# Attention tiles of 4 heads x 32 queries by 128 keys in place of 2 heads x 64 queries by 160 keys

**Profiler page.** The page is one execution under the profiler, slowest core; times in us unless marked ns, Lnnn a source line. Parts: engine busy times, 40 slices in busy tenths (PEclk is TensorE's granted clock), DMA queues, the critical chain, the costliest instruction groups (busy, mean ns, idle before and its releaser), DMA issues.

```text
span 934.0 us, 19280 instructions
## 1 busy us (share of the span) xinstructions
PE 828.6 (89%) x6298; PEld 720.8 (77%) x6298; DVE 707.9 (76%) x1493; ACT 581.8 (62%) x1297; POOL 505.4 (54%) x555
## 2 busy tenths in 40 slices
PE   4688999899889998899898998899988999979866
PEld 3566787699767977789776997679877898769866
DVE  5777788887788677887688767887778877886644
ACT  3665676766767666676566667676666766765432
POOL 2464336755567554685467555665546845665320
PEclk9989999999999999999999999999999999999869
DMA  6110300000100101000100001001010011000100
GB/s 174 46 49 1 98 24 1 1 25 20 58 1 1 42 2 58 1 12 31 59 1 1 24 20 58 1 1 36 7 58 1 2 40 35 1 1 2 42 4 23
DMA packets 22703, 24.83 MB, mean 27 GB/s; under 512 B 5056, under 2 KB 20048, under 8 KB 22624
## 3 DMA queue, kind: packets, MB, share of 16 engines
q1 hardware_dynamic: 22624, 23.65, 8.3%
HBM read 19.45 MB, written 4.19 MB: 25 GB/s over the span
## 4 chain that ended last, share of the span: by engine, by line
PE 54%; DVE 21%; ACT 14%; issue 8%; POOL 1%; DVEq 1%; DMA 0%; ACTq 0%; POOLq 0%; SPq 0%
PE ring L520 34%; PE ps_s L471 8%; PE ps_t L483 3%; ACT turned L731 3%; DVE nmax L833 3%; ACT scratch L773 3%; ACT prob L705 3%; DVE qrot L957 2%; ACT turned L730 2%; PE ps_s L468 2%; DVE kwin L982 2%; DVE straight L941 2%; DVE st L880 2%; ACT p_h L712 1%; DVE p_l L839 1%
## 5 line engine op out<-in xcount | busy, mean ns | idle before, releaser
L1152 POOL TENSOR_TENSOR turned<-turned,cs 128x512 f32<-128x512 f32 x160 | 207.9, 1303 | 85.2 <-ACT turned L731 85.0
L712 ACT ACTIVATE p_h<-ps_t 128x640 f16<-128x640 f32 x128 | 89.8, 702 | 149.0 <-PE ps_t L487 148.9
L471 PE MATMUL ps_s<-kwin,qrot 128*128 128x160 f32 x1024 | 182.5, 305 | 0.0
L705 ACT ACTIVATE prob<-ps_s,nmax 128x160 f32<-128x160 f32 x512 | 159.4, 396 | 34.8 <-DVE nmax L833 32.2
L941 DVE TENSOR_TENSOR straight<-ring,cs 128x512 f32<-128x512 f32 x160 | 110.1, 688 | 81.8 <-ACT turned L731 80.8
L471 PEld LDWEIGHTS ps_s<-kwin,qrot 128*128 128x128 f32 x1024 | 158.0, 195 | 5.3
L730 ACT ACTIVATE turned<-ring 64x512 f32<-64x512 f32 x160 | 95.0, 594 | 106.0 <-PE ring L520 85.2
L1195 POOL COPY pfront<-prob 128x128 f32<-128x128 f32 x128 | 50.1, 391 | 135.2 <-ACT prob L705 134.9
L839 DVE SCALAR_TENSOR_TENSOR p_l<-ps_t,p_h 128x640 f16<-128x640 f32 x128 | 105.0, 820 | 20.8 <-ACT p_h L712 20.1
L833 DVE TENSOR_REDUCE nmax<-ps_s 128x4 f32<-128x640 f32 x128 | 104.3, 815 | 15.3 <-PE ps_s L471 15.3
L520 PE MATMUL ring<-xt_h,wq_h 128*128 128x512 f32 x256 | 110.7, 433 | 4.8 <-DVE wq_l L919 4.5
(11 more groups left out here) (135 smaller groups left out, 2069.2 us busy)
## 6 DMA issues: line engine op xcount, KB each, us to landing
xa<-in_L_attn_x SPq DMA_DIRECT2D x8, 512.0 KB, 4.2
cs<-in_tables SPq DMA_DIRECT2D x8, 512.0 KB, 3.3
scratch<-in_L_attn_x SPq DMA_DIRECT2D x8, 512.0 KB, 5.0
out<-scratch SPq DMA_DIRECT2D x16, 256.0 KB, 3.1
scratch<-in_L_attn_wq SPq DMA_DIRECT2D x4, 512.0 KB, 6.0
m<-in_mask SPq DMA_DIRECT2D x8, 160.0 KB, 3.2
scratch<-in_L_ffn_w_up_q SPq DMA_DIRECT2D x1, 1024.0 KB, 5.7
scratch<-in_L_ffn_w_down_q SPq DMA_DIRECT2D x1, 1024.0 KB, 5.0
```

The costliest lines, as they stand in the source:

```text
L471: mm = pe.matmul(ps_s[:, bb, pr * KEYS:(pr + 1) * KEYS], qrot[:, g % 2, blk, 2 * pr:2 * pr + 2, :].rearrange("p r q -> p (r q)"), kwin[:, ...
L705: e = nc.scalar.activation(prob[:, k, :], ps_s[:, k // 2, (k % 2) * KEYS:(k % 2 + 1) * KEYS], ACT.Exp, bias=nmax[:, n % 2, k:k + 1])
L712: nc.scalar.activation(p_hl[0][:, m % 2, :], ps_t[:, 0:5 * P], ACT.Copy, scale=PSCALE).then_inc(ph_done, 1)
L1152: G.tensor_tensor(turned[:, n % 2, :], turned[:, n % 2, :], cs[:, 1, :], ALU.mult).then_inc(sin_done, 1)
```

**Old kernel.**

| | before |
|---|---|
| device time, median of 3 | 932.15 us (932.05 to 932.81) |
| span of the profiled execution | 934.0 us |
| TensorE matmuls, busy | 828.6 us (89%) |
| TensorE weight loads, busy (overlaps matmuls) | 720.8 us (77%) |
| VectorE, busy | 707.9 us (76%) |
| ScalarE, busy | 581.8 us (62%) |
| GpSimd, busy | 505.4 us (54%) |
| chain that ended last: TensorE / VectorE / ScalarE | 54% / 21% / 14% |

**Task.**

```python
# 16 query heads, 4 key/value heads (4 query heads share one), DQK = 128, DV = 16
band = (j <= i) & (j > i - 64)            # 64 keys up to the query's own
front_ok = (j < 32) & (j <= i - 64)       # and the first 32 keys of the sequence
mask = where(band | front_ok, 0, -inf)
q, k = rope(x @ wq), rope(x @ wk)
v = x @ wv
attn = softmax(q @ k.T / sqrt(128) + mask)
out = (attn @ v) @ wo
x = x + layernorm(out)
x = x + layernorm(ffn(layernorm(x)))      # 256 -> 1024 -> 256, relu, 4-bit weights with a rank-16 term
```

**Patch.** A tile holds all 4 heads of a group by 32 queries, and its keys are 96 of the band and the 32 front ones: 128 in all. A set has 4 tiles of 128 x 128, so that the scores of a set fill one PSUM bank; two banks alternate. The front tile with its gather, its transpose and its product is gone. The rotated keys are written once, in order, to `krot`, and the values once to `vnat`; DMAs on the sync engine's queue spread both into overlapping windows (`kwin`, now for two groups in turn, and `vwin`). The normalised heads come out with heads in the partitions, and eight DMAs a chunk move them to where the output projection wants them. The rotation is done in place in `qrot` and `krot`, two more of its sums are on GpSimd, and the jobs are spread anew over the slots. The loop's body holds two chunks.

```diff
-KEYS = 2 * WIN + FRONT
-SLOTS = NG * BLK // 2
+QB = 32
+BLK = CH // QB
+KEYS = WIN + QB + FRONT
+SETBLK = P // QB
+SLOTS = NG * BLK // SETBLK
...
-    4: [(LAST, ("wo", 0)), (LAST, ("wo", 1)), (NOW, rope("k", 2))],
-    5: [(NOW, rope("q", 2, 3))],
+    5: [(NOW, rope("q", 2, 2)), (NOW, rope("k", 2))],
...
-        ps_s = ctx.enter_context(nc.psum_tensor("ps_s", [P, 2, 512], F32))
-        ps_t = ctx.enter_context(nc.psum_tensor("ps_t", [P, 1024], F32))
+        ps_s = [ctx.enter_context(nc.psum_tensor(f"ps_s{b}", [P, SETBLK, KEYS], F32)) for b in range(2)]
+        ps_t = ctx.enter_context(nc.psum_tensor("ps_t", [P, 4 * P], F32))
+        ps_v = ctx.enter_context(nc.psum_tensor("ps_v", [P, 4 * VP], F32))
...
+            def key_windows(c, g, half):
+                held(sp, rot_done, count(c, NOW, "rope", ROPE_AT[("k", g)]))
...
+                own = krot[:, g, 0:WIN + QB]
+                sp.dma_start(kwin[:, g % 2, :, 0:WIN + QB],
+                             bass.AP(own.tensor, own.offset, [own.ap[0], [QB, BLK], [1, WIN + QB]])
+                             ).then_inc(k_window[g], 16)
+                front = krot[:, g, WIN:WIN + FRONT] if half == 0 else kfr[:, g, :]
+                sp.dma_start(kwin[:, g % 2, :, WIN + QB:KEYS], front.unsqueeze(1).broadcast_to([P, BLK, FRONT])
+                             ).then_inc(k_window[g], 16)
...
+            def move_heads(c, part=None):
+                held(sp, o_done, c * NG + (NG + (part or 0)))
...
+                for r in range(REP):
+                    for half in range(2):
+                        at = (r % 2) * 64 + half * QB
+                        sp.dma_start(o2[at:at + QB, w0:w1, (r // 2) * 64:(r // 2 + 1) * 64],
+                                     oall[r * QB:(r + 1) * QB, 2 * w0 + half:2 * w1:2, :]
+                                     ).then_inc(o_turned_late if part else o_turned, 16)
...
-            def scores(c, n, body):
+            def scores(c, n, body, half):
                 g, s = divmod(n, NG)
                 if s == 0:
-                    pe.wait_ge(k_step, c * (4 * NG) + 4 * g + 4)
+                    pe.wait_ge(k_window[g], c * 32 + 32)
...
-                if body != FIRST or n:
-                    pe.wait_ge(exp_done, sets(c, n - 1))
+                if body != FIRST or n >= 2:
+                    pe.wait_ge(exp_done, sets(c, n - 2))
...
-                for bb in range(2):
-                    blk = 2 * s + bb
-                    mask = m01[:, bb, :] if s == 0 else m2[:, :]
-                    pe.matmul(ps_s[:, bb, 0:2 * KEYS], id16[:, :], mask, start=True, stop=False,
+                    pe.matmul(to[:, :, :].rearrange("p k (a h q) -> p k a h q", a=2, h=2)[:, :, :, 0, :], id16[:, :],
+                              mband[:, :, :].unsqueeze(1).broadcast_to([P, SETBLK, 2, QB]), start=True, stop=False,
                               skip_group_check=True)
-                    for pr in range(2):
-                        mm = pe.matmul(ps_s[:, bb, pr * KEYS:(pr + 1) * KEYS],
-                                       qrot[:, g % 2, blk, 2 * pr:2 * pr + 2, :].rearrange("p r q -> p (r q)"),
-                                       kwin[:, g, blk, :],
-                                       start=False, stop=True, skip_group_check=True)
+                for k in range(SETBLK):
+                    blk = SETBLK * s + k
+                    mm = pe.matmul(to[:, k, :], qrot[:, g % 2, blk, :, :].rearrange("p r q -> p (r q)"),
+                                   kwin[:, g % 2, blk, :], start=False, stop=True, skip_group_check=True)
...
                 for k in range(4):
-                    pe.transpose(ps_t[:, k * P:(k + 1) * P], prob[:, k, 0:P], id32[:, :])
-                pe.wait_ge(pf_done, sets(c, m))
-                if body != FIRST or m >= 2:
-                    pe.wait_ge(os_done, sets(c, m - 2))
-                pe.transpose(ps_t[:, 4 * P:5 * P], pfront[:, :], id32[:, :]).then_inc(t_done, 1)
+                    e = pe.transpose(ps_t[:, k * P:(k + 1) * P], prob[:, k, :], id32[:, :])
+                e.then_inc(t_done, 1)
...
-                diag = vdiag[:, 0, g, :]
-                pe.matmul(ps_v, ph[:, 4 * P:5 * P], diag, start=True, stop=False,
-                          skip_group_check=True)
-                pe.matmul(ps_v.rearrange("p (k n) -> p k n", n=VP)[:, :, 0:lo], pl[:, 4 * P:5 * P],
-                          diag.rearrange("p (k n) -> p k n", n=VP)[:, :, 0:lo], start=False, stop=False,
-                          skip_group_check=True)
...
                 elif kind == "ot":
-                    pe.wait_ge(o_done, c * NG + (label + 1) * NG + (n if isinstance(c, int) and c == NC else 0))
+                    pe.wait_ge(o_turned, c * 128 + (label + 1) * 128)
...
-            def gather_front(c, n):
...
-                G.tensor_copy(pfront[:, :].rearrange("p (k n) -> p k n", k=4), prob[:, :, P:KEYS]
-                              ).then_inc(pf_done, 1)
```

More of the change, by code:

```diff
@@ L166, in build @@
         turned = sb("turned", [P, 2, CH])
[L167 to L177, removed]
+        qrot = sb("qrot", [P, 2, BLK, REP, QB])
+        krot = sb("krot", [P, NG, WIN + CH])
+        kfr = sb("kfr", [P, NG, FRONT])
+        kwin = sb("kwin", [P, 2, BLK, KEYS])
+        vnat = sb("vnat", [P, 5, NG * VP], BF16)
+        vwin = sb("vwin", [P, BLK, NG * VP], BF16)
         nmax = sb("nmax", [P, 2, 4])
         prob = sb("prob", [P, 4, KEYS])
-        pfront = sb("pfront", [P, 4 * FRONT])
-        p_hl = [sb(f"p_{p}", [P, 2, 5 * P], F16) for p in "hl"]
+        p_hl = [sb(f"p_{p}", [P, 2, 4 * P], F16) for p in "hl"]
         osum = sb("osum", [P, 4, 4, DV + 1])
         rsum = sb("rsum", [P, 16])
-        oall = sb("oall", [P, BLK, P])
+        oall = sb("oall", [P, BLK, NG * DV])
+        o2 = sb("o2", [P, CH // WIN, P])
         ot_hl = [sb(f"ot_{p}", [P, 2, CH], F32R) for p in "hl"]
@@ L228, in build @@
         rot_done = sem("tiles_rotated")
-        k_step = sem("key_steps")
+        k_window = [sem(f"key_windows{g}") for g in range(NG)]
+        k_kept = [sem(f"keys_kept{g}") for g in range(NG)]
+        v_window = [sem(f"value_windows{i}") for i in range(2)]
+        v_kept = sem("values_kept")
+        o_turned = sem("heads_moved")
+        o_turned_late = sem("last_heads_moved")
         s_done = sem("scores_done")
@@ L264, in build @@
         fill_step = sem("fill_steps")
-        gates = {e.engine: sem(f"gate{i}") for i, e in enumerate((nc.tensor, nc.vector, nc.gpsimd))}
+        gates = {e.engine: sem(f"gate{i}") for i, e in enumerate((nc.tensor, nc.vector, nc.gpsimd, nc.sync))}
         zeroed = sem("zeroed")
@@ L293, in over_chunks @@
         def over_chunks(e, body_of):
[L294 to L297, removed]
+            body_of(0, FIRST, 0, 0)
+            with e.Fori(0, NC // 2 - 1) as i:
+                body_of(i * 2 + 1, MIDDLE, 1, i)
+                body_of(i * 2 + 2, MIDDLE, 0, i + 1)
+            body_of(NC - 1, FINAL, 1, NC // 2 - 1)
         def planned(body):
@@ L312, in build @@
         epilogue = plan_banks(EPILOGUE, older(tail))[0]
[L315 to L323, removed]
         def held(e, q, value):
@@ new lines, in key_windows @@
+            def key_windows(c, g, half):
+                held(sp, rot_done, count(c, NOW, "rope", ROPE_AT[("k", g)]))
+                if g >= 2:
+                    sp.wait_ge(s_done, sets(c, NG * (g - 2) + NG - 1))
+                elif not (isinstance(c, int) and c == 0):
+                    sp.wait_ge(s_done, sets(c - 1, NG * (g + 2) + NG - 1))
+                own = krot[:, g, 0:WIN + QB]
[5 more added lines that the diff above has]
+                             ).then_inc(k_window[g], 16)
@@ new lines, in keep_keys, with value_windows @@
+            def keep_keys(c, g):
+                sp.wait_ge(k_window[g], c * 32 + 32)
+                sp.dma_start(kfr[:, g, :], krot[:, g, WIN:WIN + FRONT]).then_inc(k_kept[g], 16)
+                sp.dma_start(krot[:, g, 0:WIN], krot[:, g, CH:CH + WIN]).then_inc(k_kept[g], 16)
+            def value_windows(c, second, half):
+                held(sp, v_wide, c * 2 + 2)
+                if not (isinstance(c, int) and c == 0):
+                    sp.wait_ge(pv_done, sets(c - 1, SLOTS - 1 if second else SLOTS - 3))
+                b0, t0 = second * (BLK // 2), second * 2
+                for j, to, at, n, back in ((0, 0, 64, 64, 1), (0, 64, 0, 32, 0), (1, 0, 96, 32, 1), (1, 32, 0, 64, 0),
+                                           (2, 0, 0, 96, 0), (3, 0, 32, 96, 0)):
+                    sp.dma_start(vwin[to:to + n, b0 + j:b0 + BLK // 2:4, :],
+                                 vnat[at:at + n, 1 + t0 - back:3 + t0 - back, :]).then_inc(v_window[second], 16)
+                if half == 0:
+                    sp.dma_start(vwin[WIN + QB:KEYS, b0:b0 + BLK // 2, :],
+                                 vnat[0:FRONT, 1:2, :].broadcast_to([FRONT, BLK // 2, NG * VP])).then_inc(v_window[second], 16)
@@ new lines, in keep_values @@
```

(176 more changed lines are left out.)

254 lines of the change are left out of this document (85 added, 169 removed).

**After the run.** Slower: a run takes 7.7% more time than it did.

The kernel became slower: 1005.64 us (1004.17 to 1006.84) against 932.48 us, measured beside it; the ratio is 1.077, with an interval of 1.075 to 1.079. The profiled execution's span went from 934.0 to 1004.6 us. TensorE's matmuls are now busy for 781.8 us (78%, before 828.6 and 89%), VectorE for 582.9 (58%), ScalarE for 555.0 (55%), GpSimd for 470.1 (47%). Every engine has less to do, and the kernel takes longer.

A forecast was written before the change was run, and what follows sets the result against it. The prediction took TensorE to stay the limit: 932 us less 83 of arithmetic, plus 35 for DMA waits, start and tail, less some 12 of old waits, gives 872 us, with 842 to 900 in 8 of 10 cases.

The forecast's parts named there:

- TensorE bounds the kernel: Mid-chunk, TensorE's matmuls are busy 101 of 110 us and the chain of waits has no gap; TensorE should stay the limit.
- The arithmetic saves 0.65 us a set, 83 us in all: On TensorE, narrower mask products and scores, and no front transpose or front products, save 0.65 us a set over 128 sets.
- 2 to 5 us of new waits on TensorE a chunk, some 30 us in all: TensorE waits for DMAs of key windows and moved heads: 2 to 5 us a chunk, some 30 us in all.
- The DMAs were priced by packets, at 45 to 55 ns each: At 45 to 55 ns a packet, one group's key windows need 12 to 14 us, a chunk 65 to 79 us of DMA.
- the rival of 90 ns a packet: Small packets at 90 ns or more make the DMA queue the limit, at about 1000 us; slower was given 0.09.
- 5 to 10 us more at the start and in the tail: Before the first and after the last chunks, the DMAs cost 5 to 10 us more.
- 12 us of waits on key copies and front values that go, and looser waits for exponentials: Some 12 us of waits on key copies and front values go; two score banks loosen the wait for exponentials.
- two slots: Key group 2 is rotated about two slots, some 12 us, before its scores; heads move in the two slots before their transposes.

**Why the prediction was wrong.**

**The main cause: the change put a trip through one in-order DMA queue between the attention and its output projection.** With TensorE no longer waiting for the moved heads, and every DMA still issued, the kernel took 931.8 us instead of 1005.6: 73.9 us, as much as the whole loss. With TensorE no longer waiting for the key windows it took 976.8 us: 28.9 us. With neither wait it took 904.0 us, below the 932.5 us of before.

**TensorE bounds the kernel: right for before, not for after.** Its matmuls were busy for 591 of 644 us in six middle chunks, and are busy for 558 of 689 us after the change.

**The arithmetic saves 0.65 us a set, 83 us in all: right.** The trace after the change shows 0.62 us a set at full clock, 79 us for 128 sets. The sum took for granted that the clock stays; in the middle chunks the granted clock fell from 0.98 to 0.89, and TensorE's busy time there by 33 us instead of 60. After a wait of 9.2 us TensorE worked for 3.7 us at a granted clock of 0.50. So work behind a wait ran slower, which the sum had not priced; what this came to in all was not isolated. The waits did not cost more than their length on balance: with 89.6 us of waits for the heads gone the kernel gained 73.9 us.

**2 to 5 us of new waits on TensorE a chunk, some 30 us in all: this is the term that failed.** The forecast named the right two places, heads and key windows, but their waits are 89.6 and 31.5 us in the trace, and cost 102 us together. Three steps lie behind the small number, the second and third of them in its direction:

- The DMAs were priced by packets, at 45 to 55 ns each from the mean of the old, larger ones. A packet took 23.6 ns, and the two DMAs of a group's key windows land 5 to 7 us after issue, not 12 to 14. This error was on the safe side, and the rival of 90 ns a packet, with a time of 1000 us, gave nearly the right time by luck, through a mechanism that did not occur: the DMA engines are busy for 28%.
- The time to issue a DMA was left out, and so was the order of the queue. Each small DMA holds the sync engine's queue for 0.65 to 0.68 us. In the chunk read, the heads were ready at 621.0 us, waited behind the reload of x and six value DMAs until 627.85, took 5.2 us to issue and 2.1 us to land. With those eight DMAs moved ahead of the reload and of the value DMAs, and nothing else changed, the kernel took 968.0 us, 37.7 us less; the rest of the heads' cost is, by the trace, their own issue and flight.
- The slots between the last heads and their transposes were taken to be 6 us long, as before. The new plan of jobs leaves one projection in each of the first three slots, and those in which TensorE did not wait take 3.1 and 4.2 us in the chunk read: TensorE was through at 625.4 us, 4.4 us after the heads were ready.

**5 to 10 us more at the start and in the tail: too low.** They were 17.6 and 8.6 us. They hold a part of the waits just named. Besides, TensorE waits once at the start for 10.7 us for the second quantised weight. Its load could go once the first weight was worked, at 101.5 us, but stood behind key windows and the copies of the kept keys in the same queue until 111.2 us; this was read in the trace, not isolated.

**12 us of waits on key copies and front values that go, and looser waits for exponentials: half right.** The old waits went, but TensorE came to wait 44 us for exponentials. Taking that wait away, on top of the other two, gave 3.4 us only (904.0 to 900.6 us), not clear of noise: TensorE then waits 40 us in the same place for VectorE's low part of the set before. VectorE is busy for 58% overall. In the longest of these waits, 27 us over seven chunks, the trace shows it held up by ScalarE, and ScalarE by a rotation's sum that the change had moved to GpSimd; no run put that sum back. How much of the 50 us between 904 and the 854 us that the arithmetic alone would give (932 less 78) hangs on it stays open.

**What to carry to other kernels.**

Replacing copies on an engine that is not the limit by DMAs cost here what the queue does in order, not what the bytes take: count the issue time of every DMA on that queue, add what stands ahead of it at the moment its data is ready, and compare that with what the waiting engine has left to do. Saved work on the bounding engine is easily lost in new gaps: here 79 us of work went and 121 us of waits for DMAs came, and some of the work behind the gaps ran at half the clock. When jobs get shorter, a distance of "two slots" gets shorter too.

**What the hardware showed.**

- Small packets were cheap: 23.6 ns on average over 192,176 packets, nine tenths of them under 512 bytes, against 55 ns for before's packets of about 1 KB. Packets of 128 bytes took 16.4 ns, of 384 bytes 22.8.
- Issuing was dear: 0.65 us for a DMA of 64 KB in pieces of 256 bytes, 1.4 to 1.7 us for most of those of 256 KB in pieces of 128 bytes. The one that follows the load of x in the queue took 2.0 to 3.2 us in the six middle chunks, and 1.66 us in the last, which has no such load.
- The granted clock fell behind gaps: 0.50 for the 3.7 us that follow 9.2 us of idle time. The eight transposes of the heads, always the first work behind the wait, took 421 ns each in the median where they took 273 before.
